# Issuing a transfer from another engine and reordering the start of a decoder layer

**Profiler page.** The page is one execution under the profiler, slowest core; times in us unless marked ns, Lnnn a source line. Parts: engine busy times, 40 slices in busy tenths (PEclk is TensorE's granted clock), DMA queues, the critical chain, the costliest instruction groups (busy, mean ns, idle before and its releaser), DMA issues.

```text
span 1160.2 us, 28770 instructions
## 1 busy us (share of the span) xinstructions
PE 1106.2 (95%) x9048; PEld 911.8 (79%) x9048; DVE 894.9 (77%) x2926; ACT 667.4 (58%) x2035; POOL 575.7 (50%) x921
## 2 busy tenths in 40 slices
PE   2999999999999999999999999999999999999774
PEld 1878888888888888888888888888888888887542
DVE  2746677778878878887887888788788878887865
ACT  3556555656566565656656565665656566565333
POOL 2654756445473635547363554736355474635220
PEclk9999999999999999999999999999999999999978
DMA  8322232232223323222332332233223222321120
GB/s 291 80 49 65 54 96 57 60 77 67 63 63 90 77 57 76 77 63 63 90 77 56 77 76 63 63 90 77 54 78 76 63 70 74 81 58 47 43 64 28
DMA packets 79815, 85.03 MB, mean 73 GB/s; under 512 B 11826, under 2 KB 66610, under 8 KB 79666
## 3 DMA queue, kind: packets, MB, share of 16 engines
q1 hardware_dynamic: 79668, 83.20, 27.6%
HBM read 19.96 MB, written 4.19 MB: 21 GB/s over the span
## 4 chain that ended last, share of the span: by engine, by line
PE 91%; DVE 2%; POOL 2%; DMA 1%; SPq 1%; issue 1%; ACT 1%; POOLq 0%; DVEq 0%; ACTq 0%
PE bank L597 16%; PE y_bank L653 10%; PE bank L607 8%; PE bank L628 7%; PE bank L639 6%; PE bank L768 5%; PE bank L618 5%; PE bank L560 4%; PE bank L616 4%; PE bank L739 3%; PE bank L756 3%; PE bank L579 3%; PE bank L695 3%; PE bank L551 2%; PE bank L641 2%; PE bank L788 2%
## 5 line engine op out<-in xcount | busy, mean ns | idle before, releaser
L513 POOL TENSOR_SCALAR probs<-probs,row_inv 128x128 f32<-128x128 f32 (+1 forms) x512 | 213.2, 435 | 297.2 <-DVE row_inv L1024 295.4
L833 ACT ACTIVATE probs<-scores,neg_max 128x128 f32<-128x128 f32 (+1 forms) x512 | 226.1, 447 | 84.2 <-DVE neg_max L1016 47.4
L1016 DVE CUSTOM_DVE_ANT_0 scores<-bank,mask_s 128x128 f32<-128x128 f32 (+1 forms) x512 | 152.1, 353 | 84.5 <-PE bank L618 84.3
L506 POOL TENSOR_TENSOR qk_rot<-qk_rot,rope_sin 128x512 f32<-128x512 f32 x128 | 163.2, 1286 | 45.8 <-DVE rope_sin L1005 44.1
L885 ACT ACTIVATE m_probs<-bank 128x512 f32<-128x512 f32 x256 | 137.0, 597 | 74.9 <-PE bank L756 46.4
L1032 DVE TENSOR_REDUCE m_max<-bank 128x2 f32<-128x512 f32 x256 | 163.4, 681 | 20.4 <-PE bank L739 20.1
L844 ACT ACTIVATE probs_t<-bank 128x384 f32<-128x384 f32 x256 | 109.7, 490 | 76.6 <-PE bank L628 75.0
L529 POOL TENSOR_TENSOR q_inv<-q_ss,power 128x4 f32<-128x4 f32 x128 | 127.2, 1021 | 33.0 <-DVE q_ss L1150 33.0
L653 PE MATMUL y_bank<-wout_s,o_t 128*128 128x256 f32 x512 | 134.2, 386 | 0.0
L1004 DVE TENSOR_TENSOR qk_rot<-bank,rope_s 128x512 f32<-128x512 f32 x128 | 87.9, 686 | 48.6 <-PE bank L597 44.4
L597 PE MATMUL bank<-x_t_high,wqkv_high 128*128 128x256 f32 x512 | 114.7, 305 | 0.0
(11 more groups left out here) (192 smaller groups left out, 2291.8 us busy)
## 6 DMA issues: line engine op xcount, KB each, us to landing
qk_t<-qk_rot SPq DMA_DIRECT2D x256, 128.0 KB, 2.5
fk_parts<-fk_high SPq DMA_DIRECT2D x128, 64.0 KB, 2.1
fq_parts<-fq_high SPq DMA_DIRECT2D x128, 64.0 KB, 2.1
x_in<-in_x_cols SPq DMA_DIRECT2D x16, 256.0 KB, 2.8
c_t<-in_ctx_cols SPq DMA_DIRECT2D x16, 256.0 KB, 2.9
z<-in_x SPq DMA_DIRECT2D x16, 256.0 KB, 2.8
fk_parts<-fk_low SPq DMA_DIRECT2D x64, 64.0 KB, 2.1
fq_parts<-fq_low SPq DMA_DIRECT2D x64, 64.0 KB, 2.1
```

The costliest lines, as they stand in the source:

```text
L506: nc.gpsimd.tensor_tensor(tile, tile, rope_sin[n % 2][:, :], ALU.add).then_inc(rot_done, 1)
L513: ins = nc.gpsimd.tensor_scalar(tile, tile, row_inv[:, n % STAT_SLOTS, t:t + 1], 1.0, ALU.mult, ALU.mult)
L833: ins = nc.scalar.activation(probs[:, n % P_SLOTS, lo:hi], scores[:, n % S_SLOTS, lo:hi], ACT.Exp, bias=neg_max[:, at, t:t + 1], scale=-1. ...
L1016: ins = nc.vector.tensor_tensor_reduce(out=scores[:, n % S_SLOTS, lo:hi], in0=ring.bank("scores", b, h)[:, lo:hi], in1=mask_s[:, lo:hi], s ...
```

**Starting point.**

| what | before |
|---|---|
| median of 3 runs | 1160.13 us (1159.35 to 1162.34) |
| the profiled execution: its own time, its span | 1161.97 us, 1160.2 us |
| TensorE busy | 1106.2 us, 95% |
| VectorE busy | 894.9 us, 77% |
| ScalarE busy | 667.4 us, 58% |
| GpSimd busy | 575.7 us, 50% |
| share of the chain that ended last: TensorE | 91% |
| share of the same chain: SyncE issuing, and transfers | 1% and 1% |
| granted TensorE clock, mean | 0.989 |

**Computes.**

```python
# x, ctx: 16 batches x 256 rows x 256 columns, f32
x = layernorm(x + local_attention(x, W_qkv, W_out))      # 16 heads of 64, rotary, window 128 looking back one
x = layernorm(x + cross_attention(x, ctx, ctx, ...))     # softmax((x Wq + bq)(ctx Wk + bk)^T / 16) (ctx Wv + bv)
x = layernorm(x + routed_heads(x, ...))                  # 16 heads of 16, see below

# routed heads
q_scaled = (q / norm(q) + query_embedding) * softplus(temperature)
attn = softmax(q_scaled @ k.T / 4)
h = attn @ v
out = (h * sum_of_gates(top 3 of 15 routed, 2 shared)) @ Wp.T + bp
```

**Modification.** Three things are changed, of which two are done by the tables alone.

1. `stack_q`, the three transfers of each quad that gather `fq_parts`, is issued by ScalarE instead of by SyncE. It has a place in ScalarE's list (a shift of 21.62 instead of 9.01 on SyncE).
2. The two "mix" steps move from -35.77 and -0.23 to 36.44 and 41.44. On TensorE they were ahead of the first unit and ahead of the first scores; now they are behind the first batch's last unit, at 36.02.
3. The "split" and "load" steps get new places. For ScalarE and VectorE the first batch's input split (`xT`) now stands ahead of the splits of the weight chunks, and the three routed splits stand ahead of the first exp. For SyncE the load of the second batch's input stands ahead of the loads of the other weights, and the loads of the routed weights stand between the first and the second pack.

```diff
 PLACES = {
-    "load": (-324.34, -289.12, -281.69, -277.92, -259.34),
-    "split": (-72.43, -63.81, -61.61, -48.47, -45.32, -39.18, -24.41, -23.03, -19.68, -15.53, -15.44, -4.41, 5.04),
     "xT": (-63.88,),
     "pack": (-48.88, -22.1, -6.65, 4.41),
-    "mix": (-35.77, -0.23),
+    "split": (-40.17, -40.07, -31.98, -31.96, -31.94, -31.92, -12.97, -12.92, -12.87, -12.82, 7.8, 7.85, 7.9),
     "unit": (-32.8, -32, -19.11, -12.99, -11.36, -9.24, -3.67, 7.75, 19.76, 30.24, 33.08, 36.03),
+    "load": (-32.53, -32.55, -32.51, -5.77, -5.75),
     "scores": (0, 12.34, 24.79, 43.18, 43.28, 52.63, 59.38, 70.83),
...
     "turn": (32.86, 37.54, 47.84, 51.82, 62.92, 69.03, 87.6, 88.49),
+    "mix": (36.44, 41.44),
...
 LATER = {
     "tensor": {...
-               "mix": -0.58, ...
     "vector": {...
-               "mix": -0.1, ... "split": -14.7, ...
+               "mix": 0.5, ...
     "scalar": {...
-               "mix": 38.75, ... "split": -15.73, ...
+               "mix": 0.5, ... "split": -3.32, "stack_q": 21.62, ...
     "gpsimd": {...
-               "mix": 0.08, ...
+               "mix": 0.5, ...
     "sync": {...
-             "load": -0.72, ... "mix": 39.8, ...
+             "mix": 0.5, ...
@@ block.sync
-                    elif name == "stack_q":
-                        sp.wait_ge(fq_high_done, b + 1)
-                        sp.wait_ge(fq_low_done, b + 1)
-                        if b:
-                            sp.wait_ge(*ring.is_ready("m_again", b - 1, 4 * i + 3))
-                            sp.wait_ge(*ring.is_ready("m_again", b - 1, 4 * i + 2))
-                        stack(fq_parts, (fq_high, fq_high, fq_low), i, q_stacked[i])
@@ block.scalar
+                    elif name == "stack_q":
+                        act.wait_ge(fq_low_done, b + 1)
+                        if b:
+                            act.wait_ge(*ring.is_ready("m_again", b - 1, 4 * i + 3))
+                            act.wait_ge(*ring.is_ready("m_again", b - 1, 4 * i + 2))
+                        for j, part in enumerate((fq_high, fq_high, fq_low)):
+                            nc.scalar.dma_start(fq_parts[j:P:PARTS + 1, 2 * i:2 * i + 2, :].bitcast(F32),
+                                                part[2 * D3 * i:2 * D3 * (i + 1), :, :].bitcast(F32))\
+                                .then_inc(q_stacked[i], 16)
```

More of the change, by code:

```diff
@@ L120 @@
                "m_again": 0.46, "m_back": 8.84, "m_exp": -77.31, "m_max": 2.59, "m_scores": -0.38, "m_turn": 1.42,
[L121 to L124, removed]
+               "m_values": 0.58, "mask": -20.92, "norm": 0.65, "norm2": -0.18, "norm3": -0.02, "own": -18.95,
+               "pack": 54.28, "power": 11.87, "scaled": -42.63, "scores": -0.72, "soft": 27.39, "split": 3.1,
+               "stack_k": -2.89, "sum3": -19.12, "turn": -0.48, "unit": -0.01, "v_copy": -11.12, "values": 0.34,
+               "x1T": 1.78, "xT": 59.75, "xq": 11.24, "y": -5.24, "z1": 22.39},
     "vector": {"cross_norm": 0.05, "cross_turn": -4.47, "cross_values": -25.49, "exp": 70.22, "factor": 11.08,
@@ L127 @@
                "load": -0.62, "m_again": 1.88, "m_back": 8.76, "m_exp": -20.38, "m_max": 1.88, "m_turn": 0.12,
[L128 to L131, removed]
+               "m_values": 19.23, "mask": -3.26, "mix": 0.5, "norm": -0.28, "norm1": 28.02, "norm2": 1.67,
+               "norm3": -9.32, "scaled": -0.38, "soft": 0.32, "squares": 22.19, "stack_q": 25.11, "sum3": 8.29,
+               "v_copy": 0.2, "values": -11.05, "x2T": -0.13, "xT": 23.62, "xq": 12.3, "y": -10.22, "z1": -50.46,
+               "z2": -21.71},
     "scalar": {"cT": -0.13, "cross_scores": 5.29, "cross_values": 23.94, "exp": -1.68, "factor": 7.88, "fq": 22.75,
@@ L134 @@
                "m_exp": -0.61, "m_max": -11.49, "m_scores": 5.57, "m_turn": -5.51, "m_values": 0.7, "mask": 0.21,
-               "mix": 38.75, "norm1": -2.21, "norm2": 36.45, "norm3": 3.02, "own": -14.79, "pack": -28.41,
-               "power": -12.9, "scaled": -9.32, "scores": 24.54, "soft": 9.76, "split": -15.73, "stack_k": -0.54,
-               "stack_q": -2.11, "sum3": -31.68, "unit": 0.94, "v_copy": -10.42, "values": -0.28, "xT": 20.3,
+               "mix": 0.5, "norm1": -2.21, "norm2": 36.45, "norm3": 3.02, "own": -14.79, "pack": -28.41,
+               "power": -12.9, "scaled": -9.32, "scores": 24.54, "soft": 9.76, "split": -3.32, "stack_k": -0.54,
+               "stack_q": 21.62, "sum3": -31.68, "unit": 0.94, "v_copy": -10.42, "values": -0.28, "xT": 20.3,
                "xq": -12.01, "xv": 2.5, "y": 25.72, "z1": -1.2},
@@ L140 @@
                "fv": -11.8, "gate_exp": 3.23, "load": -0.05, "m_exp": 47.92, "m_max": -2.27, "m_turn": 24.14,
-               "m_values": 5.41, "mask": 8.01, "mix": 0.08, "norm": -6.02, "norm2": -23.1, "norm3": -6.68,
+               "m_values": 5.41, "mask": 8.01, "mix": 0.5, "norm": -6.02, "norm2": -23.1, "norm3": -6.68,
                "own": -0.73, "pack": -19.5, "power": -5.68, "scaled": 2.55, "scores": -7.97, "soft": 11.17,
@@ L146 @@
              "ffn": -6.43, "fk": 29.93, "fq": 13.65, "fqT": -0.03, "fv": -26.72, "gate_exp": -7.38, "hT": 0.28,
[L147 to L150, removed]
+             "m_exp": -0.62, "m_scores": 0.3, "m_turn": -0.08, "m_values": 0.29, "mix": 0.5, "norm": -19.33,
+             "norm3": -10.32, "own": 14.73, "pack": 16.31, "power": -0.33, "scores": 50.99, "soft": 0.08,
+             "split": -44.57, "squares": -12.8, "stack_k": 49.19, "stack_q": 9.01, "unit": -23.31, "v_copy": 14.31,
+             "values": -5.17, "x1T": -15.65, "x2T": -4.28, "xT": -0.1, "xv": 22.5, "z2": -3.35},
 }
```

**After the run.** Run time went up by 0.84%.

| | before | after |
|---|---|---|
| median | 1160.33 us (1159.35 to 1162.34, 4 runs) | 1171.51 us (1168.88 to 1173.55, 4 runs) |
| ratio to before, 95% interval | | 1.0084 (1.0068 to 1.0100) |
| the profiled execution, its span | 1161.97 us, 1160.2 us | 1168.88 us, 1167.1 us |
| TensorE busy | 1106.2 us | 1118.2 us |
| ScalarE busy | 667.4 us | 668.5 us |

The change makes the kernel slower by 0.84%. The profiled execution after is the lowest of its four, so the traces show 6.9 us of a difference that is 11.2 us between the medians.

What follows compares the result with a forecast made beforehand. TensorE was taken to bound the kernel. From 1160 us, 7 us gained at the start, no lasting stall in the middle and 1 us lost in the drain gave 1154 us, between 1147 and 1164 us.

Steps and rivals of the forecast that it cites:

- The issues on ScalarE: Middle and drain: twelve issues per batch, about 0.59 us each, fit on ScalarE without lasting stall; the drain costs about 1 us.
- the terms of 0 and 1 us: Forecast costs of issuing on ScalarE: no lasting stall in the middle, about 1 us in the drain.
- The rival: Every batch: the last quad's scores wait 1 us on ScalarE's late issues, about 1170 us; chance of slower 0.13.
- The start: Start of the kernel: first unit near 6.3 us, TensorE idle 16 us instead of 22.8, so 7 us gained.
- The loads: Start: pack behind bulk loads, first scores about 24 us; routed weights may land at 27 to 29, first exp near 30.

**Why the prediction was wrong.**

The prediction was 1154 us, faster by 0.5%; the kernel took 1171.5 us and was slower by 0.84%. The main cause is that ScalarE, not SyncE, issues the transfers of the routed queries' parts. That part alone, put on the kernel before, took 1171.1 us beside 1162.5 us, a ratio of 1.0068. The new start alone (the new places of factor, splits and loads, with SyncE issuing) took 1162.6 us, a ratio of 1.0002.

**The issues on ScalarE. The prediction: ScalarE is busy for 60% of its time, so it has room for 7 us of issues in a batch, no stall lasts, and the drain (the end, where no next batch fills the engines) costs 1 us.** This step failed, and it turned the sign: the terms of 0 and 1 us measured 1.4 and 6.3 us in the trace of the kernel that has the issuing alone, up to the last batch's first y (its product with the first attention's output weights, at 1029 us before) and behind it. The size of one issue was right (0.59 us expected, 0.54 and 0.62 us in the median, up to 1.66 us), but a mean busy share doesn't say that work can be put in at any place. ScalarE walks through its list in order, so an issue costs twice. The exps behind it are late: in the kernel with the issuing alone, two exps of the routed heads began at 908.31 us instead of 905.80 us behind three issues, and TensorE lost 1.0 us. And the issue is late behind whatever ScalarE waits for. In the drain of the changed kernel, ScalarE's timeline reads

```profile
1131.76 0.38 ACT L885 ACTIVATE h_sums<-bank 128x256 f32<-128x256 f32 x1 [3.87 <-PE bank L761]
1132.39 0.60 ACT L878 ACTIVATE m_probs<-bank 128x512 f32<-128x512 f32 x1 [0.25 <-PE bank L749]
1132.84 0.48 ACTq L892 DMA_DIRECT2D fq_parts<-fq_high  x1
```

where SyncE, in the kernel before, sent the same transfers at

```profile
1125.48 1.11 SPq L412 DMA_DIRECT2D fq_parts<-fq_high  x2
```

and TensorE, in the changed kernel, then waits for them ahead of the scores of the last quad (four routed heads):

```profile
1136.24 0.50 PE L732 MATMUL bank<-fk_parts,fq_parts 63*128 63x256 f32 x4 [2.13 <-issue]
```

The transfers leave 7.4 us later, and TensorE waits 2.1 us. Half of the 7.4 us isn't the issue's own: TensorE was 3.7 us behind at the product ahead of this wait (1133.70 us beside 1129.98 us). When the last quad's issues were moved ahead of the copy and the exp, in the kernel with the issuing alone, the wait went and the time was 1169.3 us instead of 1171.1 us, a difference that the scatter of the runs doesn't confirm. An earlier point of the drain costs as much: in this stretch of the changed kernel, ScalarE's copy of h_sums (the routed heads' sums) stands behind 0.75 us of waiting for VectorE's low part, which the issues need, and 2.2 us of issues,

```profile
1075.02 0.60 ACT L789 ACTIVATE fq_high<-bank 128x512 fp32r<-128x512 f32 x1 [2.42 <-PE bank L536]
1076.37 1.12 ACTq L892 DMA_DIRECT2D fq_parts<-fq_high  x2
1077.52 1.06 ACTq L892 DMA_DIRECT2D fq_parts<-fq_low  x1
1078.69 0.38 ACT L885 ACTIVATE h_sums<-bank 128x256 f32<-128x256 f32 x1 [3.07 <-issue]
...
1080.66 0.47 ACT L853 ACTIVATE cross_p<-bank,cross_stat 128x256 f32<-128x256 f32 x1 [1.59 <-PE bank L732]
```

and the cross softmax's exps behind it begin 3.8 us later than in the kernel before, whose timeline has them at

```profile
1076.90 0.47 ACT L860 ACTIVATE cross_p<-bank,cross_stat 128x256 f32<-128x256 f32 x1 [2.63 <-DVE cross_stat L1098]
```

Of these 3.8 us, 2.1 us were there ahead of the issues (the row at 1075.02 us began at 1072.94 us before). TensorE goes from 2.1 to 3.0 us behind there, and then to 5.1 us by 1089 us, as its matmuls run at the lower level of the clock (0.63 us for a matmul that took 0.38 us; the granted clock from 1080 to 1092 us was 0.72, and 1.00 before). Part of this came back, since the kernel before met the lower level a little later. With SyncE issuing for the last two batches alone, and ScalarE for the first fourteen, the kernel took 1166.5 us beside 1163.1 us: 3.4 us of loss in the first fourteen batches, and by the medians the larger part, 4 to 5 us, in the last two.

The Trainium skill, "DMA: Bandwidth & Descriptors", section "Issuing engines are not separate DMA queues", says that transfers started by the scalar and the sync engine run on the same 16 DMA engines, and that issuing from several saves only the sequencer's time to start them, usually small beside the transfer. The traces are in keeping with the first: in the kernel before, the transfers of the queries' and of the keys' parts all landed after 2.1 us in the median; in the changed kernel, ScalarE's took 2.2 and 2.4 us, and SyncE's own, which are issued beside them and were not changed, 2.3 and 2.4 us. They also show that the time to start them is not small here: in the changed kernel three issues take ScalarE 1.8 us in the median and up to 2.8 us, about as long as one transfer takes to land.

**The rival. The prediction: at the worst the last quad's scores wait 1 us in every batch, about 1170 us.** It named the right part and nearly the time, but not the pattern. The delays are hidden in most batches, a few show losses of 0.7 to 1.0 us (at 570, 909 and 1042 us in the changed kernel), and the drain holds the rest. The first two of these losses stand behind the two longest of ScalarE's 192 issues, 1.61 and 1.66 us; the third stands behind three of the usual length.

**The start. The prediction: 16 us of idle time instead of 22.8, so 7 us gained.** The sum of idle time was right by chance: TensorE waited 5.7 + 2.5 + 3.3 + 4.6 = 16.1 us. Its parts and its use were wrong. The lead at the first y was 0.9 us, because the term for the clock was missing: up to the first y TensorE was busy for 40.2 us (56.33 - 16.1) with matmuls that took 34.4 us before (57.22 - 22.8), and these 5.8 us are nearly all of what 6.7 us less idle time should have given. With four waits in 40 us, the granted clock was 0.66 from 30 to 45 us, which is the lower level (1.2 instead of 2.4 GHz) for two thirds of it, where before it was 1.00. Pairs of 256-column matmuls took 0.63 us behind the waits, and 0.40 us later:

```profile
32.80 0.63 PE L590 MATMUL bank<-x_t_low,wqkv_high 128*128 128x256 f32 x2
...
44.98 0.40 PE L590 MATMUL bank<-x_t_low,wqkv_high 128*128 128x256 f32 x2
```

The Trainium skill, "TensorE: Matmul & The Clock Gate", section "What's actually happening", says that the lower level is the default and that activity releases it. The trace agrees in these rows.

The changed kernel led by 17.0 us at the first scores, 22.18 us beside

```profile
39.16 0.49 PE L616 MATMUL bank<-qk_t 64*128 64x128 f32 x4
```

in the kernel before. Up to there it had already paid some 3 us: the units took TensorE 14.0 us beside their wait of 2.5 us, and 11.0 us before, as the first of them came at the lower level (0.63 us for a pair). It then gave back 3.4 us at the scores that wait for the second pack (the transfer that gathers their queries and keys), 1.7 us to the lower level behind them, 4.6 us at the first turn of probabilities, which waits for the first exp, 2.6 us to the lower level behind that, and 3.8 us to the factor of the cross scores, which was only moved.

**The loads. The prediction: the first pack stands behind the bulk loads, the routed weights land at 27 to 29 us, and the first exp comes near 30 us.** This was a misreading of the tables. The loads' shift on SyncE is dropped in the change, so -32.55 stands behind the first pack at -32.57, and the routed loads (-5.77) stand behind the second pack (-5.79), not ahead of it as the description of the change has it. SyncE's timeline in the changed kernel:

```profile
14.49 2.68 SPq L455 DMA_DIRECT2D qk_t<-qk_rot  x4
17.21 0.61 SPq L420 DMA_DIRECT2D wout_s<-in_w_out  x1
...
25.95 2.55 SPq L455 DMA_DIRECT2D qk_t<-qk_rot  x4
...
29.19 0.49 SPq L427 DMA_DIRECT2D x_kept<-in_routed_w  x1
```

The first pack was free of the loads and the first scores came at 22.2 us, not 24. The routed weights were asked for only at 29.2 us, where the kernel before had

```profile
17.63 0.68 SPq L427 DMA_DIRECT2D x_kept<-in_routed_w  x1
```

They were there for ScalarE at 34.5 us, and held the first exp until 36.05 us. With only the three routed splits moved behind the early exps, on top of the new start alone, the kernel took 1156.0 us instead of 1162.6 us, a ratio of 0.9947 to the kernel before. So nearly the 7 us that I forecast for the start are there to be had, but this change doesn't take them.

What stays open is the share of the lower clock in the drain. No run held the clock and changed the waits, and both kernels meet the lower level there. Nor was it settled why one issue sometimes takes 1.7 us instead of 0.5 us. Beside the two longest on ScalarE, SyncE had one of 1.75 us under way at the same time. But an overlap isn't needed: in the kernel before, where SyncE alone issues, 12 of the same 192 issues took over 1 us, and there no exp stood behind them.

**What to carry to other kernels.**

Before a transfer's issue goes to a computing engine, read from the timeline what stands ahead of it and behind it in that engine's order, not the engine's mean busy share. Three issues took ScalarE 1.8 us in the median and up to 2.9 us, delayed exps by 2.5 us, and in the drain left 7.4 us later than from SyncE, of which about half was the lag that the kernel already had. When a start is reordered, follow each load to its first reader: three splits ahead of the first exp, whose load had slipped from 17.6 to 29.2 us, cost 6.6 us, all that the new start had to give. And count idle time with the clock behind it: 6.7 us less idle time gave a lead of 0.9 us.

**What the runs showed of the hardware that I had not expected.**

An issue of one 64 KB transfer on ScalarE took 0.54 or 0.62 us in the median, but up to 1.73 us, and in that case its engine's next exps came 2.5 us late. SyncE's issues of the same transfers, before, took 0.59 us in the median and up to 1.87 us. With both engines issuing, the time to landing went from 2.1 us to between 2.2 and 2.4 us, for the transfers of both.
